# Value matmuls of an attention block: two half-width products into two halves of PSUM's rows in place of two zero-padded products added up

## The diff under test

Both products of a pair had 128 stationary columns, of which 64 were zeros, and were added in all 128 rows of PSUM. Now each has only its own 64 stationary columns and writes its own 64 rows of PSUM, as a group of accumulation by itself. The layout of `vst`, the memsets and the loads into it stay.

```diff
             for e in range(2):
                 a = 2 * uu + e
                 for par in range(2):
-                    mm = t.matmul(psO[k % 2][:, (a % 4) * 128:(a % 4 + 1) * 128],
-                                  vst[u % 3][:, par * 8 + a, :],
+                    mm = t.matmul(psO[k % 2][par * 64:par * 64 + 64, (a % 4) * 128:(a % 4 + 1) * 128],
+                                  vst[u % 3][:, par * 8 + a, par * 64:par * 64 + 64],
                                   pt[G % 2][:, (par * 2 + e) * 128:(par * 2 + e + 1) * 128],
-                                  start=par == 0, stop=par == 1)
+                                  start=True, stop=True)
             mm.then_inc(s_pv, 1)
```

## The program it belongs to

```python
q = (x @ Wq.T).reshape(N, S, H, hd).transpose(0, 2, 1, 3)   # k, v likewise
att = jnp.einsum('nqhd,nkhd->nhqk', q, k)
att = jax.nn.softmax(att / jnp.sqrt(hd), axis=3)
out = jnp.einsum('nhqk,nkhd->nqhd', att, v).reshape(N, S, D)
return out @ Wo.T + bo
```

## The kernel as it stood

| | us |
|---|---|
| time, median of 3 runs (lowest to highest) | 1354.76 (1354.26 to 1356.59) |
| profiled execution, span of the slowest core | 1344.0 |
| spans of the 8 cores in it | 1332.8 to 1344.0 |
| TensorE busy, matmuls | 1296.0 |
| weight loads (they overlap matmuls) | 734.8 |
| VectorE busy | 838.6 |
| ScalarE busy | 571.4 |
| GpSimd busy | 398.7 |

### One profiled run, no edit

The page is one execution under the profiler, slowest core; times in us unless marked ns, Lnnn a source line. Parts: engine busy times, 40 slices in busy tenths (PEclk is TensorE's granted clock), DMA queues, the critical chain, the costliest instruction groups (busy, mean ns, idle before and its releaser), DMA issues.

```text
span 1344.0 us, 25955 instructions; the slowest of 8 cores (1332.8 to 1344.0 us)
## 1 busy us (share of the span) xinstructions
PE 1296.0 (96%) x8256; PEld 734.8 (55%) x8256; DVE 838.6 (62%) x1460; ACT 571.4 (43%) x1572; POOL 398.7 (30%) x874
## 2 busy tenths in 40 slices
PE   4999999999999999998999999999999999999995
PEld 2587777777777777453444444444444444444442
DVE  6358778999999976672645545445454452226887
ACT  1246666666666665562222222122222221212665
POOL 3025444555555533331100101001010110001876
PEclk9999999999999998999999999999999999999998
DMA  9989999766667768739322222222222213019878
GB/s 201 194 148 152 169 162 174 188 166 166 165 167 181 173 187 266 231 111 253 125 94 80 94 93 80 95 78 85 91 88 69 66 56 68 0 32 344 266 248 253
DMA packets 129445, 196.76 MB, mean 146 GB/s; under 512 B 72576, under 2 KB 82816, under 8 KB 126848
## 3 DMA queue, kind: packets, MB, share of 16 engines
q1 hardware_dynamic: 112976, 168.37, 41.3%
q0 software_dynamic: 16336, 26.74, 15.0%
HBM read 153.14 MB, written 79.69 MB: 173 GB/s over the span
## 4 chain that ended last, share of the span: by engine, by line
PE 90%; DMA 5%; DVE 2%; issue 1%; POOL 1%; SPq 0%; ACT 0%; DVEq 0%; another core or an unknown queue 0%; POOLq 0%; ACTq 0%
PE ps_big L322 16%; PE ps_s L437 10%; PE ps_big L449 10%; PE ps_s L449 10%; PE ps_big L437 10%; PE ps_big L310 8%; PE ps_big L350 7%; PE ps_big L333 3%; PE ps_s L508 3%; PE ps_big L508 2%; PE ps_o L508 2%; PE ps_o L386 2%; PE ps_s L369 2%; PE ps_t L399 1%; PE ps_t L415 1%; DMA xrb<-xr 1%
## 5 line engine op out<-in xcount | busy, mean ns | idle before, releaser
L995 POOL TENSOR_SCALAR pn<-p,rl 128x128 bf16<-128x128 f32 x512 | 181.7, 373 | 301.1 <-DVE rl L605 301.1
L880 ACT ACTIVATE p<-ps_s,nm 128x128 f32<-128x128 f32 x512 | 181.4, 366 | 119.0 <-DVE nm L609 113.2
L695 DVE SCALAR_TENSOR_TENSOR ti<-ti,tg 128x512 f32<-128x512 f32 x64 | 44.2, 690 | 139.5 <-ACT tg L931 139.5
L322 PE MATMUL ps_big<-xT,wq 128*128 128x256 bf16 x1024 | 123.6, 275 | 1.0 <-DMA wq<-wqT 1.0
L310 PE MATMUL ps_big<-wv,xT 128*128 128x512 bf16 x512 | 122.9, 388 | 0.2 <-DVE xT L568 0.2
L350 PE MATMUL ps_big<-wo,zT 128*128 128x512 bf16 x512 | 120.7, 379 | 0.8 <-ACT zT L891 0.8
L322 PE MATMUL ps_big<-xT,wk 128*128 128x256 bf16 x1024 | 121.2, 273 | 0.0
L322 PEld LDWEIGHTS ps_big<-xT,wq 128*128 128x128 bf16 x1024 | 98.7, 99 | 12.3 <-issue 1.2
L609 DVE TENSOR_REDUCE nm<-ps_s 128x4 f32<-128x512 f32 x128 | 88.4, 691 | 27.0 <-PE ps_s L369 24.2
L880 ACT ACTIVATION_READ_ACCUMULATOR p<-ps_s,nm 128x1 f32 x512 | 104.1, 203 | 0.0
L322 PEld LDWEIGHTS ps_big<-xT,wk 128*128 128x128 bf16 x1024 | 97.7, 98 | 10.7
(11 more groups left out here) (163 smaller groups left out, 2485.5 us busy)
## 6 DMA issues: line engine op xcount, KB each, us to landing
z_scr<-zb SPq DMA_DIRECT2D x32, 512.0 KB, 9.5
h<-x_scr SPq DMA_DIRECT2D x29, 512.0 KB, 6.9
out<-h SPq DMA_DIRECT2D x28, 512.0 KB, 4.0
xin<-x SPq DMA_DIRECT2D x26, 512.0 KB, 7.0
zb<-z_scr SPq DMA_DIRECT2D x24, 512.0 KB, 4.3
xrb<-xr SPq DMA_DIRECT2D x24, 512.0 KB, 3.5
x_scr<-xrb SPq DMA_DIRECT2D x24, 512.0 KB, 2.9
vst<-v_scr SPq DMA_DIRECT2D x64, 128.0 KB, 6.9
```

The costliest lines, as they stand in the source:

```text
L322: mm = t.matmul(bank[:, e * 256:(e + 1) * 256], w[:, ft * D + c * 128:ft * D + (c + 1) * 128], xT[n % 2][:, ft * 512 + half * 256:ft * 512 ...
L880: ex = a.activation(p32[G % 2][:, c], psS[G % 2][:, c], AF.Exp, bias=nm[G % 2][:, pk:pk + 1], accum_out=ls[G % 2][:, pk:pk + 1])
L995: op = g.tensor_scalar(pn[G % 2][:, c], p32[G % 2][:, c], rl[G % 2][:, pk:pk + 1], 1.0, AL.mult, AL.mult)
```

## A guess before measuring

TensorE was taken to bound the kernel where the change acts; 1354.8 + 25.1 (exposed loads) - 14.7 (full overlap) = 1365 us, with 1340 to 1385 us in 8 of 10 cases; slower 0.45, within 0.2% 0.25, faster 0.30.

## Measured

Slower: a run takes 0.51% more time than it did.

The changed kernel took 1360.84 us, the median of 7 runs, where the kernel before took 1354.26 us (7 runs, 1350.83 to 1356.59) in the same comparison: a ratio of 1.0051, 95% interval 1.003 to 1.0072, so about 7 us slower.

What follows compares the result with a forecast made beforehand.

Steps and rivals of the forecast that it cites:

- both terms: At the 128 value-matmul blocks on TensorE: 25.1 us more for 256 changes of shape, 14.7 us less for overlapping pairs.
- a load that has hidden behind the matmul ahead of it is exposed at each change of shape: At both edges of each value-matmul block: one 98 ns weight load exposed per change, 256 x 98 ns = 25.1 us.
- the forecast's choice, the exposed load: At full-to-half-width changes and back, it took one exposed weight load, 25.1 us, rather than an emptied array, up to 41.5.
- The forecast's price for an emptied array: At the same 256 changes: the array empties, up to 162 ns each, 41.5 us; with the overlap 1382 us.
- its two prices: Per change of the array's shape: 98 ns for an exposed load, or up to 162 ns for an emptied array.
- two products of a pair stream side by side because they use different halves: Inside each value-matmul block: pairs overlap in different column halves, halving the block, 128 x 0.115 = 14.7 us less.
- what a block costs comes through almost whole: From 97 to 606 us TensorE is busy 504.41 of 509.00 us, so block costs reach the end almost whole.

## Review

### Why the time came out this way

The main cause is the passage between full and half width of the array's stationary columns. A block is the value matmuls that TensorE does in one go, four in both kernels. Each of the 128 visits to half width cost TensorE 227 ns, 29.1 us in all, and gave back only 112 ns, 14.3 us. The forecast was 1365 us, 10 us slower: it charged each of the 256 passages (in and out) with one weight load that nothing hides (98 ns, 25.1 us in all) and credited half of the value matmuls' time (14.7 us). Slower was right, and both terms were there at about that size; the reasons given for them were right only in part.

- **The price of a passage.** The step was: a load that has hidden behind the matmul ahead of it is exposed at each change of shape. The trace of the changed kernel shows a price at both edges. On the way in it is 93 to 94 ns. On the way out the next group starts 152 ns after the last product, where it was 56: 96 ns. To this come two slow first intervals: 80 ns from the first pair of products to the second where later pairs of a longer block follow after 55, and 11 ns more between the first two matmuls of the group behind. All together: at the doubled rate a block of four would take 2 x 56 = 112 ns from its first start to the next group; it takes 235, and 93 ns more ahead of it and 11 behind, so 227 ns a block and 128 x 0.227 = 29.1 us, where 25.1 were forecast. When the products of two steps were issued as one block of eight, the same sum gave 93 + 347 + 11 - 224 = 227 ns: the price belongs to the block, not to the product. With half as many passages (eight products in a block, 64 blocks) the kernel took 1344.3 us beside 1345.9 for the kernel before, a ratio of 0.9995 (0.9977 to 1.0012): the slowdown was gone, with every half-width product still there. The same blocks of eight with zero-padded products changed nothing clear either (0.9988, 0.9972 to 1.0005), so it was not the new order that helped. That is what shows the cause.
- **What of the price is an emptied array and what an exposed load.** Not settled, but the records speak against the forecast's choice, the exposed load. No load was taken ahead at an edge, while in the kernel before they ran ahead. Yet the first matmul starts 2 to 4 ns after its load, so the wait lies ahead of the load and is not a matmul waiting through its own load; that a load takes 98 ns at full and 109 at half width, near the 93 to 96 ns at an edge, may be chance. The wait is the same behind matmuls of 512, 256 and 128 columns, as it would be if the matmul in flight had to leave the array first. The Trainium skill ("TensorEngine Tiling (Array Packing)", Key Properties) states that a change of the tiling mode drains the engine; the 93 and 96 ns agree with that. With stationary operands of 96 columns nothing was paid (a ratio of 1.0011, 0.999 to 1.0032). The forecast's price for an emptied array was at most 162 ns a passage; the measured 227 ns for two passages, 114 each, lie between its two prices.
- **The gain.** The step was: two products of a pair stream side by side because they use different halves, 14.7 us. The size was right: from the second pair on, in a block of eight, a product costs 28 ns in place of 56, 128 x 0.112 = 14.3 us. The reason was not what decides. With all four lower halves ahead of the four upper ones in a block of eight, products still started two in 55 ns, and the kernel took 1349.8 us beside 1351.6 for the kernel before. It is the half width that brings the rate, not the alternation. The Trainium skill ("TensorEngine Tiling (Array Packing)", Key Properties) says that different tiles work in parallel; products of the same half in sequence kept the rate here too.
- **From TensorE to the end.** The step was that what a block costs comes through almost whole. 29.1 - 14.3 = 14.8 us of TensorE time were paid. Between the two traces most of it came through: the mean span of the cores rose from 1338.2 to 1351.6 us, +13.4, of it 12.3 in the stretch of the value matmuls. There TensorE's waits for weights of the gates fell from 3.2 to 2.0 us (mean of the cores), probably since the loads had longer to arrive. The measured times rose by less: by 6.6 us in the first comparison (1354.26 to 1360.84) and by about 8 to 9 us when the same two kernels were compared once more (1351.6 to 1359.8). The records put the difference in the kernel before. In every run with both on record the time is 1.5 to 1.8 us above the slowest core's span; the traced execution of the kernel before, with 1344.0 us, was therefore some 9 us shorter than its timed runs of 1354.26, while that of the changed kernel (1359.3) was like its own. On one chip the kernel before ran as in its trace (mean span 1337.5 us), and there the changed kernel with its four products in another order, at a block 4 ns longer, had a mean span 11.7 us longer, in two runs. In the second comparison, on another chip than that one, the mean span of the kernel before was 1343.1 us; its lower mean granted clock, 0.9916 against 0.9924, is by estimate 0.0008 x 1345 = 1.1 us of that. Why it takes longer on some chips stays open: there is no trace of it from them.

So the forecast of 1365 us lay 4 us from the measured time, and in part by luck: TensorE paid 14.8 us net where 25.1 - 14.7 = 10.4 had been forecast, and the time rose by only 6.6, since the kernel before took longer in that comparison than in the trace from which the terms were read.

### What to carry to other kernels

A narrower stationary operand doubled the rate of small matmuls here, but each visit to the narrow shape cost 227 ns, the gain of about eight half-width products at 28 ns each. Count visits, not products: with four a visit this kernel lost, and with eight it broke even. By the same sum only longer runs of narrow products between wide ones would win; no run here tried more than eight. Before splitting zero-padded products, look at what stands on either side of them in the engine's list.

### What the runs showed of the hardware

- Half-width products doubled their rate whether or not neighbours used different halves: eight with alternating halves took 347 ns from the first start to the next group, eight sorted by halves 357, eight of full width 449.
- The doubled rate set in only after the first pair: 80 ns to the second pair, then 55.
- At both edges between full and half width the weight load was not taken ahead: it started 2 to 4 ns before its matmul, where at full width the block's first load began 0.21 us ahead.
- 96 stationary columns behaved as 128 do: 56 ns a product, the loads ahead of their matmuls, and nothing paid at the edges.
